# A small norm chain moved behind the residual adds, a deviation on ScalarE, equality tables on GpSimd, and interleaved top-query steps in a decoder layer's attention stage

## The edit

Four edits, all in the attention stage. The 128 x 1024 equality tables `sel_t` are made by 16 GpSimd instructions at the head of its turn in place of 2 on VectorE. The two small operations that make the squared norm (`mean_sq`) come after the second normalisation (`yn`) in place of before the x1 adds, and the square root on ScalarE that reads them comes after the copies of the transposed rows. The inverse deviation of the second layer norm is a square root on ScalarE and a reciprocal on VectorE, in place of an addition and a power on GpSimd. The steps of `top_queries` wait for the step that they read, in place of the step before them, and are ordered so that two chains alternate.

```diff
 # GpSimd, turn(f, k, n)
+                    if k is not None:
+                        pool.wait_ge(idx_cols_ready, k + 1)
+                        apart(pool)
+                        for b in range(G):
+                            for c in range(KC):
+                                ins = pool.tensor_scalar(sel_t[:, b, c, :], iota_f1[0:HU, :], idx_cols[:, c, b:b + 1], None,
+                                                         ALU.is_equal)
+                        ins.then_inc(sel_t_ready, 1)
                     if f is not None:
                         q = heads(q_buf)
                         pool.wait_ge(max_q_done, f + 1)
...
                     if k is not None:
-                        inverse_deviation(pool, k, moments_b, eps_b, rstd_b)
                         pool.wait_ge(rstd_b, k + 1)
                         pool.tensor_tensor(spread_y, moments[:, :, 1], rstd[:, :], ALU.mult).then_inc(spread_y_done, 1)
...
 # ScalarE, turn(f, k, n)
-                    if f is not None:
-                        act.wait_ge(l2_in_done, f + 1)
-                        act.activation(l2, mean_sq, ACT.Sqrt).then_inc(l2_done, 1)
+                    if k is not None:
+                        act.wait_ge(moments_b, k * G + G)
+                        act.activation(dev_y, moments[:, :, 1], ACT.Sqrt, bias=eps_col[:, 0:1]).then_inc(deviation_b, 1)
...
                             act.activation(xn_t[:, b, :, :].rearrange("p c n -> p (c n)"), bank(1, b), ACT.Copy)\
                                .then_inc(ynt_ready, 1)
+                    if f is not None:
+                        act.wait_ge(l2_in_done, f + 1)
+                        act.activation(l2, mean_sq, ACT.Sqrt).then_inc(l2_done, 1)
...
 # VectorE, top_queries(f)
                     def step(ins):
                         nonlocal n
                         ins.then_inc(top_step, 1)
                         n += 1
-                        dve.wait_ge(top_step, f * TS + n)
+                        return n
+
+                    def after(made):
+                        dve.wait_ge(top_step, f * TS + made)
...
 # VectorE, turn(f, k, n)
-                        dve.wait_ge(idx_cols_ready, k + 1)
-                        for c in range(KC):
-                            ins = dve.tensor_tensor(sel_t[:, :, c, :],
-                                                    iota_f1[0:HU, :].unsqueeze(1).to_broadcast([HU, G, P]),
-                                                    idx_cols[:, c, :].unsqueeze(2).to_broadcast([HU, G, P]),
-                                                    ALU.is_equal)
-                        ins.then_inc(sel_t_ready, 1)
...
                         dve.tensor_reduce(head_grid(sum_sq), heads(c1), AX.X, ALU.add).then_inc(sum_sq_done, 1)
-                        dve.wait_ge(mean_q_done, f + 1)
-                        dve.scalar_tensor_tensor(mean_sq, mean_q, float(DK), mean_q, ALU.mult, ALU.mult)\
-                           .then_inc(score_step, 1)
-                        dve.wait_ge(score_step, f * 3 + 1)
-                        dve.wait_ge(sum_sq_done, f + 1)
-                        dve.tensor_tensor(mean_sq, mean_sq, sum_sq, ALU.add).then_inc(l2_in_done, 1)
...
                     if k is not None:
+                        dve.wait_ge(deviation_b, k + 1)
+                        dve.reciprocal(rstd[:, :], dev_y).then_inc(rstd_b, 1)
                         dve.wait_ge(rstd_b, k + 1)
                     for b in range(G):
...
+                    if f is not None:
+                        dve.wait_ge(mean_q_done, f + 1)
+                        dve.scalar_tensor_tensor(mean_sq, mean_q, float(DK), mean_q, ALU.mult, ALU.mult)\
+                           .then_inc(score_step, 1)
+                        dve.wait_ge(score_step, f * 3 + 1)
+                        dve.wait_ge(sum_sq_done, f + 1)
+                        dve.tensor_tensor(mean_sq, mean_sq, sum_sq, ALU.add).then_inc(l2_in_done, 1)
                     if f is not None:
                         dve.wait_ge(plogp_done, f + 1)
```

More of the change, by code:

```diff
@@ L171, in decoder_layer @@
         ctx_norm = carve(G)
-        spread_y, square_y = carve(G), carve(G)
+        spread_y, square_y, dev_y = carve(G), carve(G), carve(G)
         sum_pl = carve(P)
@@ L329, in decoder_layer @@
         sample_var = sem("sample_var")
-        eps_a, eps_b = sem("eps_a"), sem("eps_b")
+        eps_a, deviation_b = sem("eps_a"), sem("deviation_b")
         variance_ready, deviation_ready = sem("variance_ready"), sem("deviation_ready")
@@ L689, in top_queries @@
                 def top_queries(f):
-                    TS = 13
+                    TS = 14
                     n = 0
@@ L697, in step @@
                         n += 1
-                        dve.wait_ge(top_step, f * TS + n)
+                        return n
+                    def after(made):
+                        dve.wait_ge(top_step, f * TS + made)
                     dve.wait_ge(score_psum, f + 1)
-                    step(dve.tensor_scalar(score_t, bank(0, 0)[:, 0:P], 0.5, None, ALU.mult))
-                    step(dve.bn_stats(t_stats, score_t))
+                    halved = step(dve.tensor_scalar(score_t, bank(0, 0)[:, 0:P], 0.5, None, ALU.mult))
@@ L703, in top_queries @@
+                    after(halved)
+                    summed = step(dve.bn_stats(t_stats, score_t))
+                    apart(dve)
+                    first = step(dve.max(top8[:, 0, :], score_t))
+                    after(summed)
                     apart(dve)
                     dve.bn_aggr(t_mom, t_stats).then_inc(variance_ready, 1)
+                    after(first)
                     apart(dve)
-                    step(dve.max(top8[:, 0, :], score_t))
+                    struck = step(dve.match_replace(score_u, top8[:, 0, :], score_t, -3e38))
@@ L707, in top_queries @@
+                    dve.wait_ge(variance_ready, f + 1)
+                    above_zero = step(dve.tensor_scalar(t_b, t_mom[:, 0:1], 1e-6, None, ALU.add))
+                    after(struck)
                     apart(dve)
-                    step(dve.match_replace(score_u, top8[:, 0, :], score_t, -3e38))
+                    second = step(dve.max(top8[:, 1, :], score_u))
+                    after(above_zero)
+                    inverse = step(dve.reciprocal(t_b, t_b))
                     apart(dve)
-                    step(dve.max(top8[:, 1, :], score_u))
+                    step(dve.max_index(idx_u[:, 0, :], top8[:, 0, :], score_t))
@@ L711, in top_queries @@
+                    after(second)
                     apart(dve)
[L712 to L717, removed]
@@ L718, in top_queries @@
-                    dve.wait_ge(deviation_ready, f + 1)
[L719 to L722, removed]
+                    found = step(dve.max_index(idx_u[:, 1, :], top8[:, 1, :], score_u))
@@ new lines, in top_queries @@
+                    dve.wait_ge(deviation_ready, f + 1)
+                    after(inverse)
+                    scaled = step(dve.tensor_scalar(t_c, t_dev, t_b, float(TOP), ALU.mult, ALU.mult))
+                    after(found)
+                    indices = step(dve.tensor_copy(idx_f, idx_u.rearrange("p a b -> p (a b)")))
+                    after(scaled)
+                    clipped = step(dve.tensor_scalar(t_a, t_c, float(TOP), float(MIN_TOP), ALU.min, ALU.max))
+                    after(clipped)
@@ L723, in top_queries @@
+                    raised = step(dve.tensor_scalar(t_c, t_a, MAGIC, None, ALU.add))
+                    after(raised)
+                    dve.tensor_scalar(factor, t_c, MAGIC, None, ALU.subtract).then_inc(factor_ready, 1)
                     dve.wait_ge(keep_psum, f + 1)
-                    step(dve.tensor_scalar(kept, iota_small[:, :], bank(0, 1)[:, 0:1], None, ALU.is_lt))
+                    after(step(dve.tensor_scalar(kept, iota_small[:, :], bank(0, 1)[:, 0:1], None, ALU.is_lt)))
+                    after(indices)
```

## What the kernel has to compute

```python
x = x + attn(_layernorm(x))                 # the attention below
...                                         # D = pairwise distances of ctx_1024 and _layernorm(x)

# attn, cut
Q, K, V = x @ wq.T + bq, x @ wk.T + bk, x @ wv.T + bv         # 16 heads of 16
l2 = norm(Q); prob = softmax(Q)
q_scores = 0.5 * l2 + 0.3 * -sum(prob * log(prob + 1e-9)) + 0.2 * var(Q, ddof=1)
factor = clip(round(std(q_scores) / (mean(q_scores) + 1e-6) * 10), 3, 10)
_, top_idx = top_k(q_scores, 10)
Q_sparse = take_along_axis(Q, top_idx)
out = softmax(Q_sparse @ K.T / sqrt(16)) @ V
out = out * (arange(10) < factor[:, head 0, 0])
full = zeros.at[top_idx].set(out)
return full @ wo.T + bo
```

## Where the time went without the edit

| what | value |
|---|---|
| time, median of 3 runs | 1610.1 us (1607.73 to 1614.59) |
| profiled execution | 1613.96 us, span 1612.2 us |
| VectorE (DVE) busy, whole span | 1238.7 us (77%) |
| TensorE (PE) busy, whole span | 1181.6 us (73%) |
| GpSimd (POOL) busy, whole span | 642.5 us (40%) |
| start of `top_queries` (L701) in two turns that follow each other | 253.18 and 318.05 us |
| 250 to 315 us of the span: PE, DVE, ACT, POOL busy | 59.59, 56.13, 40.77, 24.43 us |
| 560 to 1612 us (the later stages) | not touched by the change |

### Its profile

The page is one execution under the profiler, slowest core; times in us unless marked ns, Lnnn a source line. Parts: engine busy times, 40 slices in busy tenths (PEclk is TensorE's granted clock), DMA queues, the critical chain, the costliest instruction groups (busy, mean ns, idle before and its releaser), DMA issues. The chain is left out here.

```text
span 1612.2 us, 26117 instructions
## 1 busy us (share of the span) xinstructions
PE 1181.6 (73%) x6328; PEld 938.2 (58%) x6329; DVE 1238.7 (77%) x3193; ACT 687.2 (43%) x1768; POOL 642.5 (40%) x596
## 2 busy tenths in 40 slices
PE   5699899998998822125665199999999999998000
PEld 4588788887887710015555066767777776766000
DVE  4798888888878549976775287888888887876586
ACT  2275665665756410014443044444444444444133
POOL 4252350532523100003677424334333434344596
PEclk9799999999999755556665599999999999999555
DMA  2304034042242226626772412212121121210695
GB/s 88 105 1 144 27 116 143 0 143 82 61 144 66 79 66 220 222 81 229 262 253 106 122 53 64 67 59 68 58 68 60 63 65 64 65 59 27 226 360 202
DMA packets 130369, 176.79 MB, mean 110 GB/s; under 512 B 11660, under 2 KB 109712, under 8 KB 128016
## 3 DMA queue, kind: packets, MB, share of 16 engines
q1 hardware_dynamic: 117648, 142.53, 27.6%
q0 software_dynamic: 12672, 33.71, 5.5%
HBM read 114.05 MB, written 63.19 MB: 110 GB/s over the span
## 5 line engine op out<-in xcount | busy, mean ns | idle before, releaser
L1575 PE MATMUL bank<-arena 128*128 x1088 | 240.7, 380 | 0.6 <-ACT arena L1606 0.5
L1553 PE MATMUL bank<-arena 128*128 x544 | 240.5, 595 | 0.1
L1575 PEld LDWEIGHTS bank<-arena 128*128 128x128 f32 x1088 | 204.5, 190 | 27.0 <-issue 1.1
L1508 POOL DMA_INDIRECT pair_out_scratch<-arena x136 | 140.2, 1031 | 198.5 <-ACT arena L1613 164.5
L1650 DVE TENSOR_TENSOR arena<-bank,arena 128x512 f32<-128x512 f32 x136 | 94.0, 691 | 122.2 <-PE bank L1553 122.1
L1553 PEld LDWEIGHTS bank<-arena 128*128 128x128 f32 x544 | 103.9, 191 | 116.7 <-issue 115.0
L1206 POOL DMA_INDIRECT slots_scratch<-arena x128 | 124.4, 972 | 80.1 <-issue 74.0
L1606 ACT ACTIVATE arena<-bank 128x512 f32<-128x512 f32 x136 | 70.2, 603 | 169.7 <-PE bank L1565 169.7
L1623 ACT ACTIVATE arena<-arena 128x512 f32<-128x512 f32 x136 | 85.8, 631 | 131.7 <-DVE arena L1671 128.5
L497 PE MATMUL bank<-arena 128*128 128x256 f32 x512 | 116.4, 387 | 7.1 <-DVE arena L392 7.1
L497 PEld LDWEIGHTS bank<-arena 128*128 128x128 f32 x512 | 98.8, 195 | 20.7 <-issue 7.4
(11 more groups left out here) (266 smaller groups left out, 2737.4 us busy)
## 6 DMA issues: line engine op xcount, KB each, us to landing
arena<-slots_scratch SPq DMA_DIRECT2D x136, 129.0 KB, 2.2
arena<-x_dram SPq DMA_DIRECT2D x34, 512.0 KB, 4.6
arena<-ctx_rows_dram SPq DMA_DIRECT2D x32, 512.0 KB, 6.1
arena<-pair_out_scratch SPq DMA_DIRECT2D x32, 512.0 KB, 7.6
x_scratch<-arena SPq DMA_DIRECT2D x14, 1024.0 KB, 6.9
arena<-x_scratch SPq DMA_DIRECT2D x28, 512.0 KB, 8.2
arena<-ctx_cols_dram SPq DMA_DIRECT2D x16, 512.0 KB, 9.3
arena<-w_dram SPq DMA_DIRECT2D x16, 512.0 KB, 10.4
```

Of the source, the lines that this page charges most:

```text
L1508: pool.indirect_dma_start(out=pair_out[:, :], out_offset=bass.IndirectOffsetOnAxis(ap=dest_now[j][:, u:u + 1], axis=0), in_=y[j][:, u, :], ...
L1553: ins = pe.matmul(ps[u][:, :], xs_t[:, u, c, :], pick(w1_sb, e[u])[:, :, c, :].rearrange("p e n -> p (e n)"), start=(c == 0), stop=(c == K ...
L1575: ins = pe.matmul(ps[4 + u][:, 0:D], h_t[:, u, c, :], pick(w2_sb, e[u])[:, :, c, :].rearrange("p e n -> p (e n)"), start=(c == 0), stop=(c ...
```

## Timing with the edit

New time over old: 0.9761, so faster.

The changed kernel takes 1572.12 us (median, 1570.51 to 1572.52), the kernel before 1609.05 us in the same runs: ratio 0.9761, 95% interval 0.974 to 0.9782. That is 37 us less. The first stage alone accounts for the difference: its last store is issued at 575.10 us before and at 533.55 us after, 41.55 us earlier (so the later stages start behind 575 us before, and not at 560 us), and the later stages are as long as they were.

The account below looks back on a forecast made before the run. TensorE and VectorE were taken to set the pace by turns. 3.1 us in each of seven full turns, 22 us, plus 5 us for the first and last: 1610 less 27, about 1583; predicted 1584 us, 1575 to 1607 8 times in 10.

Parts of the forecast that it names:

- the chain: Squared norm ahead of x1 adds: moving it saves 1.88 us wait and clock, costs 0.6 us; 2.7 us per turn.
- the clock: Granted clock 0.63 behind TensorE's wait for the x1 adds stretches the matmuls; about 1.5 us per turn.
- the tables: Equality tables off VectorE free 2.35 us, counted as nothing in a middle turn, where VectorE waits for query projections.
- the top-query term: Interleaving the top-query steps closes gaps between dependent steps, an estimated 0.4 us in each full turn.
- the edges: First and last turn, where VectorE is bare and tables and power stand on the path: an estimated 5 us.
- The rival: 16 GpSimd instructions shut out VectorE's normalising instructions: 4 us or more per turn, 1625 us; slower by over 0.5% 0.08.

## Afterwards

### Why the prediction was right in direction and wrong in size

The prediction said 1584 us, 1575 to 1607 us; the kernel takes 1572.1 us, 37 us less than before where 27 were forecast.

**Main cause of the gain.** TensorE and VectorE take turns at pacing the attention stage, and the change removes pauses of TensorE and the low clock that followed one of them. Between the two traces the stage is 41.6 us shorter. Some 12 us are the wait that the small norm chain (the two VectorE operations that make the squared norm) had caused ahead of the x1 adds, the residual additions that free the banks of TensorE's next matmuls: 1.75 us in each of the seven full turns, those with the projections of one group and the attention of the one before; with the chain alone put back the kernel took 1588.1 us. Some 12 us are the clock behind that wait: the second half of the matmuls of the output projection had taken 5.38 us in each full turn, while the granted clock fell to 0.50, the lower level of 1.2 GHz, and with the clock at 2.4 GHz they take 3.69 us. The shorter top queries give 7 us in the full turns (1.0 us each), the last turn 9 us, and the rest are smaller gains. That the stretch was the clock is shown by the kernel before with four matmuls that nothing reads put into the wait: the second half took 3.69 us and the kernel 1598.9 us, 11.6 us less. The clock's 12 us belong to two edits at once: moving the chain, with the deviation on ScalarE, gave 23 us alone, and shortening the top queries 21 us alone, each with the clock at the x1 adds back in all full turns.

**Right: the chain was on the path, at somewhat more than the forecast price.** The sum was 1.88 us for the wait, 1.5 us for the clock, less 0.6 us at the new place. Measured between the traces: 2.09 us earlier at the first x1 add, 1.70 us from there to the moments, 0.53 us more behind the normalisation, together 3.3 us where 2.7 were forecast. The chain's first operation, which had taken 1.85 us beside a GpSimd product, takes 0.28 us where GpSimd is idle.

The Trainium skill, page "SBUF — State Buffer", section "SBUF: two separate sides", says that a VectorE operation with two SBUF inputs and a GpSimd operation that reads SBUF lock each other out for a whole instruction. The trace agrees: the chain's first operation, whose two inputs both lie in SBUF, ends at 299.89 us, 0.15 us after GpSimd's product ended (296.06 + 3.68 us).

**Right: the tables bring nothing in a full turn.** The prediction counted nothing for the equality tables there. With the tables alone put back on VectorE the kernel took 1576.1 us: 2.35 us of work in each full turn went into a wait for the projections, and only the last turn paid, 4.1 us in the trace. That VectorE's lost busy time (33.4 us) is close to the gain is chance.

**Wrong: the size of the top-query term.** The step "interleaving the top-query steps closes gaps between dependent steps, an estimated 0.4 us" failed: the term was an estimate that rested on no row, and it was less than half of what the steps give. The steps shorten a turn by 1.03 us, as the time from the halved scores to the first normalising instruction shows (5.59 and 4.56 us); the old steps put back alone into the changed kernel cost 9.3 us (1581.4 us). Between the traces the forecast is short by some 14.5 us (41.6 against 27). Of that some 4.4 us are this term (0.63 us in each of seven full turns), 4.3 us the edges, 3.9 us the chain and the clock (0.56 us a turn) and 2.8 us pieces of the turn that had no term (0.4 us a turn); the parts are rounded and add up to a little more. With its 1.1 us in the last turn the top-query term is the largest miss.

**Incomplete: what the clock hung on.** The prediction counted the clock as a price of the wait at the x1 adds alone. This did not hurt the sum, since the change removes that wait (1.70 us a turn measured, 1.5 us forecast), but it was not the whole mechanism. The new top-query steps done alone in the kernel before left the wait of 1.88 us in place, and yet no full turn lost the clock behind it, and the kernel gained 21 us (1587.9 us). TensorE's pause at the top queries had become shorter there (0.39 us in place of 1.50 us ahead of one matmul), and the clock no longer fell behind it in six of seven full turns. The prediction had left out this second place, where the kernel before fell to 0.50 in every full turn. In all the traces the clock fell behind the x1 wait only in turns in which it had fallen behind the top queries too: eight such turns, seven of the kernel before and one of the changed kernel with the chain put back. In the ten turns that had the wait but not the earlier fall it stayed at 1.00.

**Wrong: the size of the edges.** For the first and the last turn the prediction added an estimated 5 us, which was too low: the first gave nothing, the last 9.25 us. In the last turn the tables saved 3.4 us, the deviation on ScalarE 1.6 us, the top queries 1.1 us, and a table load of ScalarE of 1.28 us left the end of the path; some 1.9 us are spread over its other pieces.

**The rival did not come.** The prediction's way to a slower kernel was that the 16 GpSimd instructions that now make the tables shut out the eight normalising instructions of VectorE for 4 us a turn. Those eight took 2.89 us in place of 2.67; it was GpSimd that took longer, 0.60 us for each of its instructions (median) where 0.53 had been assumed, and it had 12 us to spare ahead of its next operation.

**Left open.** What decides whether the clock falls behind a pause. The same wait of 1.88 or 1.89 us was followed by a fall in seven turns of seven in the kernel before, in one of seven with the chain alone put back into the changed kernel, and in none with the new top queries alone. An earlier fall behind the top queries is not enough either: three turns had it and the wait and kept the clock, two with the chain put back and one with the new top queries alone. Nor does the pause at the top queries decide by its length, since the changed kernel has the shorter one and still lost the clock there in five of seven full turns. These counts come from one traced execution of each kernel. The deviation's share in a full turn was not measured by itself.

### What to carry to other kernels

Look at the granted clock in every stretch behind a pause of TensorE, at all pauses of a loop's turn and not only at the one that the change removes: here a pause of 1.88 us cost 1.7 us more in slow matmuls, and shortening another pause of the turn gave that back. A chain of tiny dependent operations is worth measuring from its first to its last instruction, since the gaps between them do not show as busy time. Ask of work that is moved off a busy engine which wait stands right behind it: 2.35 us a turn off VectorE brought nothing in front of projections that were not done.

### What the runs showed of the hardware that was not expected

- A pause of TensorE of the same length and at the same place of the program is or is not followed by a fall of the clock to 0.50: seven falls of seven in the kernel before, one of seven with the chain put back into the changed kernel, none of seven with the new top queries alone. It fell only in turns that had already lost the clock behind their top queries, some 40 us earlier. Four matmuls of no use in the pause made the kernel 11.6 us faster.
- Beside a long GpSimd product not only the operation with two SBUF inputs stood still; the scaling of the means by a constant, with one, took 1.62 us as well and ended 0.08 us after that product. The normalising instructions, which take their two scalars from SBUF columns, lost 0.22 us in eight beside short GpSimd instructions.
- The equality tables on VectorE took 2.35 us while GpSimd was idle and 4.05 us in the last turn of the kernel before, where GpSimd's residual addition ran beside them; with the tables put back into the changed kernel, where that addition started 0.2 us ahead of them, 5.82 us.
